# Gate logits with the gate as the stationary matrix, in four column quarters of the array

## What was changed

The gate becomes the stationary matrix, padded with zeros from 8 to 32 columns. For each of the four slices of the contraction one matmul of 512 columns (the four tiles of the group) writes 32 partitions of one bank, in a column quarter of the array of its own. VectorE copies the bank out, and for each tile one matmul with a matrix of ones and zeros adds the four quarters and turns the result round to tokens by experts. The logits move into the bank of the ranks. The first product with the low tokens is split in two, with the fold between. For the last group, the ranks are counted one product earlier, slots are placed before the shared hidden product, and ScalarE's sigmoid stands between the first two tiles of rows.

```diff
-        gate = at("gate", 84, [P, C, E_N], F32)
+        gate = at("gate", 201.75, [P, C, P // C], F32)
+        one_of = at("one_of", 206.8125, [P, E_N], F32)
+        partsT = at("partsT", 203, [P, GT * P], F32)
...
             def gates(g):
-                act.wait_ge(logits_ready, 2 * g + 2)
+                act.wait_ge(logits_ready, g + 1)
...
                 if not more:
                     rows(g, 0)
+                shared_sigmoid(g, 0)
+                if not more:
                     rows(g, 1)
-                shared_sigmoid(g, 0)
...
+            def copy_parts(g):
+                if g == 0:
+                    dve.wait_ge(conv_ready, FH)
+                else:
+                    dve.wait_ge(logits_ready, g)
+                dve.wait_ge(parts_ready, g + 1)
+                nc.vector.tensor_copy(partsT[:, :], bank(PARTS)).then_inc(parts_copied, 1)
+
             def lower_x2T(g):
+                copy_parts(g)
                 dve.wait_ge(x2Th_copied, g * GT + GT)
                 for half_ in range(2):
-                    dve.wait_ge(logits_ready, 2 * g + half_ + 1)
...
             choose(3)
+            place(3)
             shared_hidden(3, 0)
-            place(3)
             schedule()
...
-            def gate_logits(g, tiles=range(GT)):
+            def gate_parts(g):
+                pe.wait_ge(x2T_copied, g * GT + GT)
                 if g > 0:
-                    pe.wait_ge(gates_ready, g)
-                for i in tiles:
-                    pe.wait_ge(x2T_copied, g * GT + i + 1)
-                    for c in range(C):
-                        col = (g * GT + i) * E_N
-                        last = nc.tensor.matmul(bank(LOGITS)[:, col:col + E_N], x2T[g % 2][:, c, i * P:(i + 1) * P],
-                                                gate[:, c, :], start=c == 0, stop=c == C - 1)
-                    if i % 2:
-                        last.then_inc(logits_ready, 1)
+                    pe.wait_ge(parts_copied, g)
+                for c in range(C):
+                    rows = slice(c * P // C, (c + 1) * P // C)
+                    last = nc.tensor.matmul(ps[rows, PARTS, :], gate[:, c, :], x2T[g % 2][:, c, :], start=True, stop=True)
+                last.then_inc(parts_ready, 1)
+
+            def gate_logits(g):
+                pe.wait_ge(parts_copied, g + 1)
+                for i in range(GT):
+                    col = LOGITS + (g * GT + i) * E_N
+                    last = nc.tensor.matmul(bank(RANK)[:, col:col + E_N], partsT[:, i * P:(i + 1) * P], one_of[:, :],
+                                            start=True, stop=True)
+                last.then_inc(logits_ready, 1)
...
+                if g == GROUPS - 1:
+                    rank(g)
                 shared_up(g, 0, (2,))
-                rank(g)
+                if g < GROUPS - 1:
+                    rank(g)
...
                 if x2 < TILES:
+                    gate_parts(g + 1)
+                shared_up(g, 1, (2,), (0,))
+                if x2 < TILES:
                     gate_logits(g + 1)
-                shared_up(g, 1, (2,))
+                shared_up(g, 1, (2,), (1,))
```

More of the change, by code:

```diff
@@ L331, in decoder_layer @@
             "sh_a_ready", "sh_sig", "sh_silu", "sh_b_ready", "hs_ready"))
-        rows_ready, dest_ready, xs_zeroed, schedule_ready, y_row_ready = (sem(n) for n in (
-            "rows_ready", "dest_ready", "xs_zeroed", "schedule_ready", "y_row_ready"))
+        rows_ready, parts_ready, xs_zeroed, schedule_ready, y_row_ready = (sem(n) for n in (
+            "rows_ready", "parts_ready", "xs_zeroed", "schedule_ready", "y_row_ready"))
         scattered = [sem("scattered%d" % a) for a in range(RING // TOP)]
@@ L342, in decoder_layer @@
         early_ready, early_added = sem("early_ready"), sem("early_added")
+        parts_copied = sem("parts_copied")
         front_step, dve_waited, pool_waited = sem("front_step"), sem("dve_waited"), sem("pool_waited")
@@ L360, in early_bank @@
         def early_bank(pos):
-            return bank((0, 1, 2, LOGITS)[pos % 4])
-        LOGITS, RANK = 6, 7
+            return bank((0, 1, 2, PARTS)[pos % 4])
+        PARTS, RANK = 6, 7
         EARLY = 6
         COUNTS = GROUPS * GT * E_N
+        LOGITS = COUNTS + E_N
         def xsT_bank(s):
@@ L934, in gates @@
             def gates(g):
-                act.wait_ge(logits_ready, 2 * g + 2)
-                cols = slice(g * GT * E_N, (g + 1) * GT * E_N)
-                nc.scalar.activation(scores[g % 2], bank(LOGITS)[:, cols], ACT.Sigmoid).then_inc(gates_ready, 1)
+                act.wait_ge(logits_ready, g + 1)
+                cols = slice(LOGITS + g * GT * E_N, LOGITS + (g + 1) * GT * E_N)
+                nc.scalar.activation(scores[g % 2], bank(RANK)[:, cols], ACT.Sigmoid).then_inc(gates_ready, 1)
             def shared_sigmoid(g, hc):
@@ L956, in rows @@
                     col = (g * TOP + k) * GT + i
-                    nc.scalar.activation(xrow(n)[:, D:].bitcast(F32), dest[:, n:n + 1], ACT.Copy).then_inc(dest_ready, 1)
+                    nc.scalar.activation(xrow(n)[:, D:].bitcast(F32), dest[:, n:n + 1], ACT.Copy)
                     nc.scalar.activation(xrow(n)[:, 0:D], x1[:, ORDER[g * GT + i], :], ACT.Copy,
@@ L1442, in _ @@
             fr = Count(dve, front_step)
+            nc.vector.reduce_sum(one_of[:, :], ident[:, :].rearrange("p (c e) -> p e c", c=C)[:, 0:E_N, :],
+                                 axis=AX.X).then_inc(tables_made, 1)
             def residual2(g, i):
@@ L2039, in _ @@
             pe.wait_ge(sw_in, 32)
-            pe.wait_ge(tables_made, 9)
-            gate_logits(0, (0, 1))
+            pe.wait_ge(tables_made, 10)
+            gate_parts(0)
             pe.wait_ge(sw13h_ready, 2)
-            shared_up(0, 0, (0, 1))
-            gate_logits(0, (2, 3))
+            shared_up(0, 0, (0, 1), (0,))
+            gate_logits(0)
+            shared_up(0, 0, (0, 1), (1,))
             transpose_conv(GT + 2)
@@ L2058, in _ @@
             transpose_conv(2 * GT + 1)
+            gate_parts(1)
+            transpose_conv(2 * GT + 2)
+            shared_up(0, 1, (2,), (0,))
             gate_logits(1)
-            transpose_conv(2 * GT + 2)
-            shared_up(0, 1, (2,))
+            shared_up(0, 1, (2,), (1,))
             transpose_conv(2 * GT + 3)
@@ L2201 @@
         "kpad": np.concatenate([np.zeros((FH, ZPAD), a["k"].dtype), a["k"]], axis=1),
-        "gate_t": a["gate"].T,
+        "gate_t": np.concatenate([a["gate"].T, np.zeros((D, P // C - E_N), a["gate"].dtype)], axis=1),
         "ebias": a["ebias"],
```

## The program it belongs to

```python
xt = x.reshape(-1, 512)                        # 2048 tokens
scores = sigmoid(xt @ gate.T)                  # gate: 8 x 512, fp32
_, sel = top_k(scores + expert_bias[None, :], 2)
top_scores = take_along_axis(scores, sel, axis=1)
order = argsort(sel.reshape(-1), stable=True)
routed = xt[order // 2] * scores_sorted[:, None]
...
for e in range(8):                             # bf16
    h = silu(xb @ w1[e].T) * (xb @ w3[e].T)
    out_r += where(expert_ids == e, h @ w2[e].T, 0)
hs = silu(xt @ shared_w1.T) * (xt @ shared_w3.T)
out = hs @ shared_w2.T                         # plus out_r, added at token_idx
```

## The kernel as it stood

| what | value |
|---|---|
| time, median of 3 (lowest to highest) | 726.25 us (724.95 to 727.15) |
| the profiled execution, its own time | 725.0 us |
| its span | 723.2 us |
| TensorE busy in the span | 621.5 us (86%) |
| granted clock, mean of the execution | 0.943 |
| granted clock in the gate of group 1 (541.1 to 544.6 us) | 1.00 |
| share of the chain that ended last, by engine | TensorE 61%, VectorE 21%, ScalarE 9% |

### Its profile

One profiled execution on the slowest core, in us unless ns is written; L12 is line 12 of the kernel. 1 busy time (PEld: TensorE's weight loads), 2 busy tenths in 40 slices (PEclk: granted clock), 3 DMA queues, 4 the chain that ended last, 5 costly groups with the idle time before them and its releaser, 6 DMA issues.

```text
span 723.2 us, 13789 instructions
## 1 busy us (share of the span) xinstructions
PE 621.5 (86%) x4263; PEld 447.9 (62%) x4290; DVE 556.2 (77%) x1336; ACT 398.6 (55%) x1068; POOL 374.8 (52%) x300
## 2 busy tenths in 40 slices
PE   0766889889889669889799999999689999999890
PEld 0455666666666437667577777777568884555330
DVE  3667899899987778999988787877768545666375
ACT  4798899899999813112122221222447761677343
POOL 1000043143143169889699999998225554555433
PEclk9898999999999969999899999999899989999996
DMA  9989999999999232182223212312039313554483
GB/s 340 377 261 290 283 224 147 163 167 147 171 168 157 64 137 65 67 181 65 65 65 109 87 65 67 129 66 89 1 48 218 85 60 116 155 162 140 143 258 124
DMA packets 68893, 103.56 MB, mean 143 GB/s; under 512 B 3889, under 2 KB 40753, under 8 KB 68337
## 3 DMA queue, kind: packets, MB, share of 16 engines
q1 hardware_dynamic: 58240, 83.73, 46.2%
q0 software_dynamic: 10608, 19.29, 11.4%
HBM read 91.94 MB, written 50.45 MB: 197 GB/s over the span
## 4 chain that ended last, share of the span: by engine, by line
PE 61%; DVE 21%; ACT 9%; issue 5%; DMA 2%; POOL 1%; SPq 0%; DVEq 0%; POOLq 0%; ACTq 0%
PE ps L1911 23%; PE ps L1998 6%; PE ps L2119 5%; DVE probs L1169 4%; ACT probs L781 4%; PE ps L1913 3%; PE ps L1741 3%; PE ps L1750 3%; PE ps L1707 2%; PE ps L2140 2%; PE ps L1971 2%; DVE kvl L1374 2%; PE ps L2163 2%; PE ps L1792 2%; DVE prod L1382 1%
## 5 line engine op out<-in xcount | busy, mean ns | idle before, releaser
L1911 PE MATMUL ps<-kvh,toep 128*128 128x512 f32 x576 | 155.0, 424 | 7.7 <-DVE prod L1382 6.3
L897 ACT ACTIVATE kvh<-kv 128x1024 fp32r<-128x1024 f32 x64 | 54.2, 847 | 173.5 <-POOL kv L602 172.2
L1911 PEld LDWEIGHTS ps<-kvh,toep 128*128 128x128 f32 x576 | 112.2, 195 | 47.1 <-issue 21.0
L602 POOL TENSOR_TENSOR kv<-x1T,ctxT 128x1024 f32 (+1 forms) x63 | 129.6, 2078 | 16.6 <-PE ps L1913 10.1
L781 ACT ACTIVATE probs<-probs,small 128x128 f32<-128x128 f32 (+1 forms) x256 | 112.4, 446 | 1.6 <-DVE small L1169 1.6
L1382 DVE TENSOR_TENSOR prod<-ps,ctxT 128x2048 f32<-128x2048 f32 x32 | 73.2, 2288 | 26.1 <-PE ps L1913 25.5
L1169 DVE CUSTOM_DVE_ANT_0 probs<-ps,maskb 128x128 f32<-128x128 f32 (+1 forms) x256 | 73.3, 352 | 13.6 <-PE ps L1741 13.0
L1392 DVE TENSOR_REDUCE red<-prod 128x256 f32<-128x2048 f32 x32 | 73.2, 2286 | 2.3
L544 POOL TENSOR_TENSOR small<-small 128x2 f32<-128x2 f32 x7 | 5.0, 712 | 134.6 <-DVE small L1221 134.6
L1911 PE MATMUL ps<-kvl,toep 128*128 128x512 f32 x288 | 71.1, 390 | 2.4 <-DVE kvl L1374 2.4
L1750 PE MATMUL ps<-ident,probs 128*128 128x128 f32 x384 | 56.4, 287 | 10.6 <-ACT probsT L790 7.7
(11 more groups left out here) (211 smaller groups left out, 1225.1 us busy)
## 6 DMA issues: line engine op xcount, KB each, us to landing
slot_dram<-kpad SPq DMA_DIRECT2D x1, 17476.0 KB, 148.7
toep_dram<-k_dram SPq DMA_DIRECT2D x1, 16384.0 KB, 70.4
toep<-toep_dram SPq DMA_DIRECT2D x16, 1024.0 KB, 5.3
w<-w_t POOLq DMA_DIRECT2D x3, 2048.0 KB, 16.6
slot_x<-slot_dram SPq DMA_DIRECT2D x39, 128.5 KB, 2.1
ctxT<-ctx_t SPq DMA_DIRECT2D x1, 4096.0 KB, 29.9
yg<-y_dram SPq DMA_DIRECT2D x16, 256.0 KB, 3.7
out<-orow SPq DMA_DIRECT2D x16, 256.0 KB, 2.0
```

The costliest lines, as they stand in the source:

```text
L602: nc.gpsimd.tensor_tensor(kv[:, s, mc:mc + 2, :].rearrange("p c (b j i) -> p (c b) j i", b=B, i=FI), over_i(filter_cols(x1T, h)[:, rows, : ...
L897: nc.scalar.activation(kvh[:, s, mc, :], kv[:, s, mc, :], ACT.Copy).then_inc(kvh_ready, 1)
L1911: nc.tensor.matmul(bank(s * C + lc), toep[:, q, k, part, block_], moving[:, s, mc, :], start=mc == 0 and part == 0 and not low, stop=low a ...
```

## On the chip

New time over old: 0.9838, so faster.

The changed kernel takes 714.74 us (median of 4 runs, 714.58 to 714.89), the kernel before 726.7 us in 4 runs (724.95 to 727.7): ratio 0.9838, 95% interval 0.9818 to 0.9858. The profiled executions have spans of 712.8 and 723.2 us, 10.4 us apart.

What follows compares the result with a forecast made beforehand. TensorE was taken to set the pace nearly alone in the third stage. Four groups saving 2.9 us each, 11.6 us, less 1.5 us given back, make 10.1 us: from 726.25 us to 716 us, range 711.5 to 721.5.

Steps and rivals of the forecast that it cites:

- TensorE sets the pace nearly alone: Third stage: TensorE's savings should reach the end unless another chain takes over.
- Each group pays for its gate and for the clock behind it, 2.9 us: Each of four groups: 1.6 us saved on the gate, 1.3 us more if the clock no longer falls.
- Quarters of the array overlap about threefold: New gate: four quarter matmuls of 512 columns overlap, taking 0.9 to 1.1 us, plus 0.9 us for the fold.
- The clock falls behind the narrow matmuls and will no longer fall: Eight matmuls behind each gate: granted clock 0.57 no longer falls, thought likely as narrow matmuls shrink to a quarter; 1.3 us.
- VectorE's copy hides: After the parts: VectorE's new copy, some 0.7 us, hides behind four shared matmuls.
- the second group gives back 1.5 us of its 2.9: Second group: about 1.5 us lost, since the parts need all four tile copies of ScalarE, the old gate only the first.
- The scatters must come forward too, and do: Last rows' scatters and slot loads, level with TensorE: come forward with the last group's ranks and places, some 8 us earlier.
- Sum: 10.1 us: Whole kernel: 11.6 us saved over four groups less 1.5 us given back by the second.
- The way to a slower kernel that was named: Gates: quarters run one after another, 4.4 us against 3.6 us, and the clock still falls: 729.5 us; chance of slower 0.04.

## Afterwards

### Why the prediction was right

The main cause of the gain is TensorE's time for the four gates: the time of the gate's own matmuls, and the clock that fell behind the narrow ones. A group's gate took 3.64 us and now takes 1.07 us for the parts (four wide matmuls in quarters of the array at once) and 0.96 us for the fold (four narrow matmuls that add the quarters). In the last three groups TensorE's busy time fell by 9.2 us, 5.3 us of it in the gate's matmuls and folds and the rest in the same other matmuls run faster; 5.1 us of this reached the end of the stage, and the rest became waiting. With the four slices put through one quarter after each other, and nothing else changed but the rows that the copy and the fold read, the parts took 3.62 us and the kernel 727.26 us, against 728.3 us for the kernel before in the same session (ratio 0.9984, 0.9935 to 1.0033): the gain was gone. The first group gained the other 3.5 us, by the gate's shorter time and by its place in the order of work, not by the clock.

Point by point:

- *TensorE sets the pace nearly alone, so what it saves reaches the end unless another chain takes over.* Right for the kernel before: in its last three groups TensorE was idle for 1.9 of 76.1 us. In the changed kernel other chains do take over in part, and it is idle for 6.1 of 71.0 us. The largest waits are 1.71 us for ScalarE's copy in the second group, 0.45 and 0.51 us for the third group's normalised rows, and 0.87 us for the last group's choice. The prediction put 1.5 us to all of this.
- *Each group pays for its gate and for the clock behind it, 2.9 us.* Right in size for the last three groups: TensorE's busy time there fell by 3.1 us each. In the first group it was another sum that gave 3.5 us. The clock's fall there was not on the path: in another execution of the same code it didn't fall, and the group took 20.9 us against 20.7 us. What counted was when VectorE got on with the low tokens. It had waited 4.16 us for logits that stood behind 16 matmuls of the shared product; now it waits for the parts alone and ends 3.6 us sooner. Two kernels in the new order, but with about 1 us more gate work in that group than the old one (4.6 and 4.7 us against 3.7 us), took 20.1 and 19.6 us against 20.7 us before and 17.1 us after. From these four times the order and the gate's shorter time gave about half of the 3.5 us each, an estimate. So it is luck that this group, too, came near its 2.9 us.
- *Quarters of the array overlap about threefold, so the parts take 0.9 to 1.1 us.* Right: 1.07 us, against 3.62 us in one quarter, a factor of 3.4. The Trainium skill's page "TensorEngine Tiling (Array Packing)", section "Theoretical Speedup", gives up to 4 times for a small dimension of at most 32; these traces show 3.4 times for fp32 and 512 columns.
- *The clock falls behind the narrow matmuls and will no longer fall.* Right. The granted clock is 1.00 behind all four gates of the changed kernel, and its executions have a mean clock of 0.957 to 0.959, against 0.936 to 0.950 in the kernel before. With the fold repeated until 16 matmuls of 8 columns stood in each group, the clock fell to 0.50 to 0.59 behind them in three of the four groups, and the kernel took 732.26 us, 5.0 us more than with about the same TensorE time added as 512-column matmuls in one quarter, where the clock stayed at 1.00. The records show TensorE busy for the whole of both stretches (4.60 of 4.60 us and 3.50 of 3.50 us), so the busy column does not tell which of them loses the clock. The Trainium skill's page "TensorE: Matmul & The Clock Gate", section "What's actually happening", gives the clock two levels, half and full, which a hardware monitor of the engine's activity sets; the levels agree with these traces (0.50 and 1.00). No run here shows what the monitor counts.
- *VectorE's copy hides, and the second group gives back 1.5 us of its 2.9, because the parts need all four tile copies.* The reason is right, the size too small. At the second group's gate the lead has shrunk from 3.5 to 1.6 us, 1.9 us, with a wait of 1.71 us for the fourth copy. Up to the next group's normalising it grows to 2.8 us only, so the second group lost 0.7 us in all and gave back 3.6 us. For TensorE the copy does hide: it ends at 541.3 us, before the fold begins at 541.9 us behind four shared matmuls. For VectorE it doesn't. The kernel before had VectorE start on the low tokens right behind ScalarE's last copy; the changed one must wait for the parts and copy them first (0.69 us), and starts 1.4 us behind the last copy. From there VectorE is busy without a gap up to the third group's normalising. But a second chain, from the fold through ScalarE's gates and rows to its sigmoid, arrives within 0.05 us of it, so removing the copy alone need not give the time back; that was not tried. Timeline of VectorE in the second group, before (first line) and after:

```profile
543.43 2.57 DVE L1471 TENSOR_TENSOR x2Tl<-x2T,x2Th 128x1024 fp32r<-128x1024 f32 x2 [0.71 <-ACT x2Th L932]
```

```profile
540.69 0.69 DVE L1479 COPY partsT<-ps 128x512 f32<-128x512 f32 x1 [1.45 <-PE ps L1987]
541.30 2.35 DVE L1487 TENSOR_TENSOR x2Tl<-x2T,x2Th 128x1024 fp32r<-128x1024 f32 x2
```

- *The scatters must come forward too, and do.* Right: their last one starts 11.6 us sooner, and TensorE waits for VectorE, not for the slots. With the old order of the last group put back in the changed kernel, TensorE waited 1.59 us for the slots and the stretch grew by 1.0 us. With the new order alone in the kernel before, the way from the last group's gate to the first transposed slots stayed at 31.4 us.
- *Sum: 10.1 us.* The profiled spans differ by 10.4 us, the medians by 12.0 us. That the sum came so close is partly luck: the groups and the order gave 8.6 us, since more was given back than thought, and 1.8 us came at the very end, mostly from four shared down records that took 1.98 us instead of 3.56 us at the higher clock.

The way to a slower kernel that was named (quarters one after another, and a clock that falls all the same) was met by halves: the kernel with one quarter had the first, at 727.26 us, and the kernel with the repeated fold the second, at 732.26 us, against 728.3 us before; the changed kernel shows neither.

### What to carry to other kernels

Where a matmul moves only a few columns against a large stationary matrix, turn it round: the small operand stationary, in column quarters of the array, and wide data moving; count both the time of the matmuls and the granted clock in the stretch behind them. The fold and the copy that this needs are free only where no other engine's chain runs through them, and what the main engine saves turns into waiting where another chain is close behind (here 4.2 of 9.2 us), so check each group by itself. Look also at what stands between a small result and the engine that waits for it: in the first group 16 matmuls of other work did. When the stage gets shorter, look at the chain that ran level with it, here the scatters, and bring it forward by as much.

### What the runs showed that was not expected

- A narrow run costs more behind it than a reading of busy shares suggests: TensorE is busy in every record, and still the next matmuls run at half clock for 3 to 7 us. It does not do so every time: in the three traces with 16 narrow matmuls in each group (the kernel before, the same with another order in its last group, and the changed kernel with its fold done four times over) the clock fell behind ten of the twelve gates. In the three traces without them it fell behind none.
- The clock at the end of the kernel differs in six profiles with the same code there: the first four shared down records took 3.56, 3.56 and 3.63 us in the three kernels with 16 narrow matmuls in each group, some 100 us earlier, and 1.98 us in each of the three without. Whether the two belong together, or the six fell so by chance, was not tried.
